# A macaron block on one core: routing steps one chunk later each, carries moved to ScalarE, blocks without GpSimd's drain

## The chip, the cores and the metric

One core of a Trainium2 chip runs the whole kernel. The metric is the device time of one execution in microseconds. The kernel before takes 1630.32 us, the median of three runs (1628.63 to 1634.74).

## What is computed

A block of three parts over 4096 tokens of 256 channels, all in 32-bit floats: half a mixture of experts, an attention with a decaying state, and half a mixture again with the same weights.

```python
x = x + 0.5 * ffn(layernorm(x))      # 15 experts, 3 per token, and one shared expert
x = x + attn(layernorm(x))
x = x + 0.5 * ffn(layernorm(x))

# ffn: comb = the three largest of softmax(x @ gate_w.T), scaled to the sum 1
h = einsum('td,efd->etf', xt, fc1_w) + fc1_b
a = gelu(h[..., F:]) * h[..., :F] * geglu_mult
y = einsum('etd,te->td', einsum('etf,edf->etd', a, fc2_w) + fc2_b, comb) + shared(xt)

# attn: shifted = the token before; five mixtures x + (shifted - x) * mus[i]
# give r, k, v, w, g; w = -exp(tanh(xw @ W_w1) @ W_w2 + b_w2); 16 heads
def step(S, inp):
    o_t = einsum('bhk,bhkv->bhv', r_t, S) + einsum('bhk,hk,bhk,bhv->bhv', r_t, u, k_t, v_t)
    S = exp(w_t)[..., None] * S + k_t[..., :, None] * v_t[..., None, :]
# o: normalised per head, scaled, times silu(g), times W_o
```

## The kernel before

Three phases follow one another: `phase_experts("m1")`, `phase_attention`, `phase_experts("m2")`, with `end_phase` between them (L109): it clears the semaphores and then meets all engines at a barrier. Every phase consists of blocks (`nc.Block()`), in which each of the five engines has a program of its own, written out in order; engines meet only through semaphores. At the end of a block each engine drains its work and all meet at a barrier; on GpSimd this drain also settles the DMAs that it generated.

An expert phase has two blocks. `route` walks over 8 chunks of 512 tokens (`NC`, `C`): `stats` and `scales` on VectorE and `deviation` on ScalarE give the layer norm's numbers, `norm` on ScalarE and GpSimd applies them, `turn_x` on TensorE turns the chunk, `turned` on ScalarE copies it, `scores` makes the gate's logits, `scored` copies them, `turn_s` turns them back, `find` on VectorE takes the three largest, `ranks` counts the tokens ahead of each in its expert by matmuls. `soften` and `shares` make the weights, `count`, `pads` and `place` the positions; GpSimd then scatters each token's row to its three places in device memory, one indirect DMA for each 128 rows (`send`, 96 and, in the first phase, 15 more for padding). Meanwhile TensorE computes the shared expert: `turn(c)` with four `fc1` and, for the chunk before, `fc2`, in split precision (high and low part; `ws1_low`, `x_low`, `a_low` on VectorE make low parts). `fold_shared` (L509 to L517) multiplies the shared expert's second matrix by its multipliers and splits it; it stood on VectorE after the first product of `turn(0)`. ScalarE stores each chunk's result.

`experts` then goes over 110 blocks of 128 rows, with the result of each added to device memory by an indirect DMA of GpSimd. In the second phase GpSimd adds two halves of the result at the end with four accumulating DMAs (L839).

The attention walks over 8 chunks of 512 tokens too, but with the steps of three to four chunks interleaved: `body(it)` of each engine is a list of `do(step, chunk, ...)`, an order written out by a planner. The recurrence takes 16 value channels of a head in turn: ScalarE's `repeat(n, v)` lays out v, TensorE's `spread` turns it into a PSUM bank (two of them, `psV`), VectorE's `recur` multiplies it by k (L1281) and scans (L1286), GpSimd's `read` multiplies the state by r (L1182), TensorE's `head_sums` adds up. `carry(n, b)` copies the last state of four channels ahead of the first place of the next chunk (L1273). `normalise` takes a reciprocal and multiplies (L1304, L1305), `scales` makes the layer norm's reciprocal and offset `nb` (L1240, L1241). `mus` and `mix` make the five mixtures, `mixed` on GpSimd completes them; `receptance`, `key`, `value`, `decay_1`, `decay_2` and `gate_x` project them. All of them and `turn_y`, `low_rank`, `turn_sums`, `turn_o`, `output` take turns in the four banks of `psA`.

Of the kernel before, what the change touches and what calls it, by code (L numbers as in the profile page):

```python
# [86 lines left out]
def macaron_kernel(nc, x, mu_x, W_x1, W_x2, x_biasT, W_r, W_w1, W_w2, b_w2, W_k, W_v, W_g, u, gn_w, gn_b,  # L87
# [4 lines left out]
    with ctx:  # L92
# [60 lines left out]
        def route(tag, x_src, w1, w2, sums):  # L153
# [17 lines left out]
            with ExitStack() as sc:  # L171
# [82 lines left out]
                block = sc.enter_context(nc.Block())  # L254

                @block.sync
                def _(sp):
# [35 lines left out]
                    sp.wait_ge(s_fold, 2)  # L293
# [18 lines left out]
                def _(pool):  # L312
# [69 lines left out]
                def _(dve):  # L382
# [126 lines left out]
                    def fold_shared():  # L509
                        dve.wait_ge(s_ws2, 32)  # L510
                        for k in range(KFS):
                            last = dve.tensor_scalar(ws2[:, k, :], ws2[:, k, :], gms[:, k:k + 1], None, ALU.mult)
                        ch.link(last)
                        dve.tensor_copy(ws2s[:, 0, :, :], ws2[:, :, :]).then_inc(s_fold, 1)
                        dve.wait_ge(s_fold, 1)
                        dve.tensor_tensor(ws2s[:, 1, :, :], ws2[:, :, :], ws2s[:, 0, :, :].bitcast(FP32),
                                          ALU.subtract).then_inc(s_fold, 1)  # L517

# [40 lines left out]
                    for c in range(NC + 3):  # L559
# [20 lines left out]
                    turn(0, (fold_shared, lambda: place(1), lambda: shares(1), lambda: place(2)))  # L580
# [7 lines left out]
                def _(act):  # L588
# [65 lines left out]
                    for c in range(NC + 2):  # L654
                        if c < NC:
                            deviation(c)
                        if c >= 2:
                            scored(c - 2)
                        if 1 <= c <= NC:
                            norm(c - 1)  # L660
                            turned(c - 1)
# [5 lines left out]
                        if c == NC - 1:  # L667
                            act.preload_act_table(ACT.Exp)
                        if c == NC:
# [1146 lines left out]
```

## Time and profile before

| what | us |
|---|---|
| median of three runs | 1630.32 |
| profiled execution | 1635.08 |
| its span, first to last instruction | 1633.4 |
| TensorE busy in the span | 1415.6 |
| VectorE busy | 893.1 |
| GpSimd busy | 895.1 |
| ScalarE busy | 822.8 |

The mean clock granted to TensorE is 0.918 of 2.4 GHz. The busy times are sums over the whole span. The phases differ in what they wait for, so the table tells only that TensorE works for most of the time; each stretch has to be read by itself. The routing block of the first phase ends at about 217 us, its experts at 562, the attention runs from 570 to 1051, the second routing to 1268, the second experts to 1605, and the accumulating DMAs end near 1630.

### The profile page before, as it was taken

To read this page: it belongs to the slowest core of one execution; us is meant where nothing else is said; L and a number is where in the kernel's file an instruction comes from. 1 tells how busy PE (TensorE), PEld (TensorE's weight loads), DVE (VectorE), ACT (ScalarE), POOL (GpSimd) and SP (SyncE) were. 2 spreads that over 40 slices of the span, in tenths; PEclk is the share of its full clock that TensorE was granted. 3 is DMA by queue.
4 is the path that set the end of the run, shared out by engine and by line. 5 is a ranking of instruction groups with operands and counts; after the bars stand their busy time and mean duration, and the time that the engine had idled before them with its cause. 6 is when DMAs were issued, how large, how long until landed. Compare 5 with 4: busy or idle time off the path is not lost. (4 is left out here: it accounts for less than half of the span.)

```text
span 1633.4 us, 29225 instructions
## 1 busy us (share of the span) xinstructions
PE 1415.6 (87%) x8822; PEld 1119.8 (69%) x8823; DVE 893.1 (55%) x2156; ACT 822.8 (50%) x1707; POOL 895.1 (55%) x737
## 2 busy tenths in 40 slices
PE   4699969999999639999999996367998899999992
PEld 3478869999999514454545544246787899999991
DVE  6864513333333226999999999358543233333330
ACT  4333436666666315555465453152343566666660
POOL 3377725555555425787777776125773355555552
PEclk9899979999999858988899998668999999999996
DMA  8365635555555341001111000324564455555555
GB/s 295 108 214 180 228 93 91 90 92 90 91 91 93 48 138 52 13 14 52 65 65 53 26 14 26 102 79 162 181 221 146 96 92 91 89 89 92 85 83 113
DMA packets 140475, 165.15 MB, mean 101 GB/s; under 512 B 20227, under 2 KB 124995, under 8 KB 139811
## 3 DMA queue, kind: packets, MB, share of 16 engines
q0 software_dynamic: 42192, 61.14, 21.4%
q1 hardware_dynamic: 89750, 94.57, 19.1%
q10 hardware_dynamic: 8448, 8.39, 1.5%
q8 instruction: 43, 0.70, 0.2%
q14 instruction: 42, 0.34, 0.1%
HBM read 88.38 MB, written 84.80 MB: 106 GB/s over the span
## 5 line engine op out<-in xcount | busy, mean ns | idle before, releaser
L936 PE MATMUL m_eph<-m_exT,m_ew1s 128*128 128x128 f32 x3520 | 432.0, 276 | 0.0
L936 PEld LDWEIGHTS m_eph<-m_exT,m_ew1s 128*128 128x128 f32 x3520 | 413.5, 193 | 0.4 <-issue 0.3
L898 DVE SCALAR_TENSOR_TENSOR m_eaT<-m_eph,m_ew1s,m_ege 128x128 f32<-128x128 f32 x440 | 134.2, 347 | 410.5 <-ACT m_ege L864 410.5
L830 POOL DMA_INDIRECT sum_scratch<-m_ey,m_esidx x110 | 170.9, 1553 | 177.2 <-DVE m_esidx L889 173.6
L864 ACT ACTIVATE m_ege<-m_eph,m_ew1s 128x128 f32<-128x128 f32 x440 | 137.4, 363 | 218.7 <-PE m_eph L936 218.6
L849 ACT ACTIVATE m_ew1s<-m_w 128x1028 f32 x220 | 233.0, 1059 | 25.2 <-issue 15.2
L362 POOL DMA_INDIRECT xg_scratch<-m_xg,m_pos x192 | 198.1, 1032 | 78.3 <-issue 58.2
L947 PE MATMUL m_epy<-m_w,m_eaT 128*128 x880 | 226.6, 380 | 0.0
L722 PE MATMUL m_ph<-m_xTs,m_ws1s 128*128 128x512 f32 x768 | 185.6, 400 | 10.9 <-DVE m_aT L547 10.9
L1182 POOL TENSOR_TENSOR t_P<-t_S,t_rT 128x512 f32<-128x512 f32 x128 | 162.1, 1274 | 56.3 <-DVE t_S L1286 42.4
L722 PEld LDWEIGHTS m_ph<-m_xTs,m_ws1s 128*128 128x128 f32 x768 | 146.6, 193 | 44.9 <-DVE m_aT L547 8.1
L1286 DVE TENSOR_TENSOR_SCAN t_S<-t_dec,t_S,t_psV 128x512 f32<-128x512 f32 x128 | 163.9, 1280 | 6.7
L947 PEld LDWEIGHTS m_epy<-m_w,m_eaT 128*128 128x128 f32 x880 | 150.0, 190 | 13.9
L830 POOL DMA_INDIRECT out_x<-m_ey,m_esidx x55 | 85.8, 1560 | 117.7 <-DVE m_esidx L889 112.5
L1159 POOL TENSOR_TENSOR t_xi<-t_tm,t_yT 128x512 f32<-128x512 f32 x80 | 88.8, 1117 | 73.2 <-DVE t_tm L1268 65.0
L830 POOL DMA_INDIRECT x_scratch<-m_ey,m_esidx x55 | 86.0, 1563 | 71.1 <-DVE m_esidx L889 68.2
L1673 PEld LDWEIGHTS t_psV<-ident,t_rep 128*128 128x128 f32 x512 | 60.1, 148 | 91.4 <-issue 70.3
L907 DVE TENSOR_SCALAR m_ey<-m_epy,m_eshare 128x256 f32<-128x256 f32 x220 | 104.6, 475 | 2.3 <-PE m_epy L947 2.3
L722 PE MATMUL m_py<-m_ws2s,m_aTs 128*128 128x256 f32 x768 | 104.8, 295 | 0.0
L1673 PE MATMUL t_psV<-ident,t_rep 128*128 128x128 f32 x512 | 86.4, 295 | 21.1 <-DVE t_S L1286 19.5
L926 PE MATMUL m_epT<-ident,m_exg 128*128 128x128 f32 x440 | 85.3, 276 | 18.8 <-DMA m_exg<-xg_scratch 18.8
L722 PEld LDWEIGHTS m_py<-m_ws2s,m_aTs 128*128 128x128 f32 x768 | 99.4, 196 | 0.0
(194 smaller groups left out, 1991.7 us busy)
## 6 DMA issues: line engine op xcount, KB each, us to landing
m_exg<-xg_scratch SPq DMA_DIRECT2D x220, 136.0 KB, 2.2
m_w<-in_fc_wT SPq DMA_DIRECT2D x30, 512.0 KB, 5.2
t_part<-sum_scratch SPq DMA_DIRECT2D x16, 512.0 KB, 5.8
m_w<-in_fc_wT SPq DMA_DIRECT2D x30, 256.0 KB, 6.5
m_xg<-in_x SPq DMA_DIRECT2D x8, 512.0 KB, 7.4
sum_scratch<-m_xr ACTq DMA_DIRECT2D x8, 512.0 KB, 5.2
x_scratch<-t_x SPq DMA_DIRECT2D x8, 512.0 KB, 2.9
t_xr<-x_scratch SPq DMA_DIRECT2D x8, 512.0 KB, 3.9
```

What stands on the lines that cost most here:

```text
L362: pool.indirect_dma_start(out=xg_dram[:, :], out_offset=bass.IndirectOffsetOnAxis(ap=idx, axis=0), in_=rows, in_offset=None).then_inc(s_sc ...
L722: last = pe.matmul(dst, left(i, n), right(j, n), start=start and t == 0, stop=t == len(terms) - 1)
L830: pool.indirect_dma_start(out=sums[b % 2][:, :], out_offset=bass.IndirectOffsetOnAxis(ap=sidx[b % R][:, 0:1], axis=0), in_=y[b % R][:, :], ...
L849: act.activation(w1s[q % R][:, :], w1[:, bass.ds(e * W1, W1)], ACT.Copy).then_inc(s_w1, 1)
L864: last = act.activation(ge[q % 2][:, f, :], ph[q % 2][:, KF + f, :], ACT.Gelu, bias=w1s[q % R][:, b1 + KF + f:b1 + KF + f + 1])
L898: last = dve.scalar_tensor_tensor(aT[q % 2][:, f, :], ph[q % 2][:, f, :], w1s[q % R][:, b1 + f:b1 + f + 1], ge[q % 2][:, f, :], ALU.add, A ...
L907: dve.tensor_scalar(y[q % R][:, :], py[q % 2][:, :], share[q % R][:, 0:1], None, ALU.mult).then_inc(s_ysb, 1)
L936: last = pe.matmul(ph[q % 2][:, f, :], w1s[q % R][:, k * 2 * F + f * P:k * 2 * F + (f + 1) * P], xT[q % 2][:, k, :], start=k == 0, stop=k ...
L947: last = pe.matmul(py[q % 2][:, :], aT[q % 2][:, k, :], w2[:, bass.ds(e * (KF * D) + k * D, D)], start=False, stop=k == KF - 1)
L1182: pool.tensor_tensor(Pr[v % 8][:, :], St[:, v, 0:C], rT[n % 2][:, :], ALU.mult).then_inc(S["P"], 1)
L1286: dve.tensor_tensor_scan(St[:, v, 1:C + 1], dec[n % 2][:, :], psV[v % 2][:, :], St[:, v, 0:1], ALU.mult, ALU.add).then_inc(S["S"], 1)
L1673: last = pe.transpose(psV[v % 2][:, i * P:(i + 1) * P], rep[v % 4][:, i, :], ident[:, :])
```

## The change

- `route`: scores, their turning, `find` and `ranks` come one chunk later each than before on ScalarE, TensorE and VectorE; `ws1_low` and `x_low(0)` come earlier; TensorE starts the shared expert with one `fc1` ahead of the last two `ranks`.
- `fold_shared` goes from VectorE to GpSimd, ahead of the scatters; who waited for its two steps now waits for six.
- The blocks of `route` and `experts` end without GpSimd's drain; the attention's block keeps it. The first `end_phase` is dropped, the second stays.
- Attention: `carry` goes from VectorE to ScalarE, the product of `normalise` to GpSimd (`normalised`), the offset of the layer norm to GpSimd (`offset`) with a negated mean from ScalarE (`nm`). All five orders are new: `gate_x`, `bonus_sum` and others stand elsewhere among the `spread`s, and the steps use other banks of `psA` (the mixtures, the decay, the bonus sum and the output in banks 1 to 3, the rest in banks 0 and 1), with waits to match.

The core of the diff, eight columns of indentation taken off:

```diff
 # route and experts
-        block = sc.enter_context(nc.Block())
+        block = sc.enter_context(nc.Block(no_gpsimd_drain=True))
 # route, SyncE ahead of the loads of fc2_wT
-            sp.wait_ge(s_fold, 2)
+            sp.wait_ge(s_fold, KFS + 2)
 # route, GpSimd, after the normalisations and ahead of the scatters
+            pool.wait_ge(s_ws2, 32)
             pool.wait_ge(s_normp, NC)
+            for k in range(KFS):
+                pool.tensor_scalar(ws2[:, k, :], ws2[:, k, :], gms[:, k:k + 1], None, ALU.mult).then_inc(s_fold, 1)
+            pool.wait_ge(s_fold, KFS)
+            pool.tensor_copy(ws2s[:, 0, :, :], ws2[:, :, :]).then_inc(s_fold, 1)
+            pool.wait_ge(s_fold, KFS + 1)
+            pool.tensor_tensor(ws2s[:, 1, :, :], ws2[:, :, :], ws2s[:, 0, :, :].bitcast(FP32),
+                               ALU.subtract).then_inc(s_fold, 1)
+            pool.wait_ge(s_fold, KFS + 2)
             pool.wait_ge(s_norma, NC)
 # route, VectorE
-            for c in range(NC + 3):
+            for c in range(NC + 4):
                 if c < NC:
                     stats(c)
                 if 1 <= c <= NC:
                     scales(c - 1)
-                if c >= 3:
-                    find(c - 3)
-                if c == 1 and first:
+                if c >= 4:
+                    find(c - 4)
+                if c == 2 and first:
                     split_bias()
-                if c == 7:
+                if c == 6:
+                    ws1_low()
+                if c == 8:
+                    x_low(0)
                     soften(0)
-                if c == 8:
+                if c == 10:
                     shares(0)
-                    ws1_low()
-                if c == 9:
-                    x_low(0)
...
-            turn(0, (fold_shared, lambda: place(1), lambda: shares(1), lambda: place(2)))
+            turn(0, (lambda: place(1), lambda: shares(1), lambda: place(2)))
 # route, ScalarE
-            for c in range(NC + 2):
+            for c in range(NC + 3):
                 if c < NC:
                     deviation(c)
-                if c >= 2:
-                    scored(c - 2)
+                if c == NC - 1:
+                    act.preload_act_table(ACT.Exp)
                 if 1 <= c <= NC:
                     norm(c - 1)
-                    turned(c - 1)
+                if 2 <= c < NC + 2:
+                    turned(c - 2)
+                if c >= 3:
+                    scored(c - 3)
...
-                if c == NC:
+                if c == NC + 1:
                     soft_part(0)
 # route, TensorE
             def turn(c):
                 pe.wait_ge(s_xlo, c + 1)
+                if c == 0:
+                    pe.wait_ge(s_wlo, 1)
                 for f in range(KFS):
                     fc1(c, f)
+                    if f == 0 and c == 0:
+                        ranks(NC - 2)
+                        ranks(NC - 1)
...
-            for c in range(NC):
-                turn_x(c)
-                if c:
-                    turn_s(c - 1)
-                scores(c)
-                if c >= 3:
-                    ranks(c - 3)
-            turn_s(NC - 1)
-            for c in range(NC - 3, NC):
-                ranks(c)
-            pe.wait_ge(s_wlo, 1)
+            for c in range(NC + 2):
+                if c < NC:
+                    turn_x(c)
+                if 1 <= c <= NC:
+                    scores(c - 1)
+                if c >= 2:
+                    turn_s(c - 2)
+                if c >= 4:
+                    ranks(c - 4)
 # attention
-        steps = range(-2, NC + 4)
+        steps = range(-5, NC + 2)
 # attention, GpSimd
+            def offset(n):
+                pool.wait_ge(S["rs"], n + 1)
+                after(pool, S["y"], n)
+                pool.tensor_tensor(nb[:, :], nm[:, :], rs[:, :], ALU.mult).then_inc(S["nb"], 1)
+            def normalised(n):
+                pool.wait_ge(S["gs"], n + 1)
+                o_h = o[:, :, :].rearrange("p i (h v) -> p (i h) v", v=DV)
+                pool.tensor_tensor(o_h, o_h, bcast(gs[:, :], 2, DV), ALU.mult).then_inc(S["on"], 1)
 # attention, VectorE
-                scales(sd, mv, rs, nb, S["rs"])
+                dve.reciprocal(rs[:, :], sd[:, :]).then_inc(S["rs"], 1)
...
-            def carry(n, b):
-                after(dve, S["P"], 16 * (n - 1) + 4 * b + 4)
-                dve.tensor_copy(St[:, 4 * b:4 * b + 4, 0:1],
-                                St[:, 4 * b:4 * b + 4, C:C + 1]).then_inc(S["ca"], 1)
...
-                ch.link(dve.reciprocal(gs[:, :], gv[:, :]))
-                dve.tensor_tensor(o_h, o_h, bcast(gs[:, :], 2, DV), ALU.mult).then_inc(S["on"], 1)
+                after(dve, S["on"], n)
+                dve.reciprocal(gs[:, :], gv[:, :]).then_inc(S["gs"], 1)
 # attention, ScalarE
             def deviation(n):
                 load(ACT.Sqrt)
                 act.wait_ge(S["st"], n + 1)
+                after(act, S["nb"], n)
+                act.activation(nm[:, :], mv[:, :, 0], ACT.Copy, scale=-1.0)
...
+            def carry(n, b):
+                if n == 0:
+                    act.wait_ge(S["cst"], 4)
+                after(act, S["P"], 16 * (n - 1) + 4 * b + 4)
+                act.activation(St[:, 4 * b:4 * b + 4, 0:1], St[:, 4 * b:4 * b + 4, C:C + 1],
+                               ACT.Copy).then_inc(S["ca"], 1)
 # attention, TensorE, body
+                do(mus, it + 3, 1, 0)
+                do(spread, it + 2, 6)
+                do(gate_x, it + 2)
+                do(spread, it + 2, 7)
+                do(mus, it + 3, 2, 0)
+                do(mus, it + 3, 1, 1)
+                do(bonus_sum, it + 2)
+                do(spread, it + 2, 8)
+                do(receptance, it + 3)
...
 # the end of macaron_kernel
 phase_experts("m1", x.rearrange("a t d -> (a t) d"), sums_dram)
-end_phase()
 phase_attention()
```

## Rows read from the trace of the kernel before

**Rows 1.** stretch, us; busy PE, PEld, DVE, ACT, POOL; clock; DMA share; GB/s.

```profile
4.83:60.16 55.33, 28.41 (x242) 19.21 (x242) 40.11 (x223) 24.08 (x44) 10.03 (x23) 0.90 0.62 203
60.16:101.00 40.84, 34.37 (x166) 27.41 (x164) 35.69 (x80) 15.30 (x22) 29.14 (x28) 0.96 0.59 200
101.00:213.24 112.24, 109.28 (x639) 95.30 (x638) 48.25 (x84) 39.32 (x58) 85.40 (x84) 0.97 0.58 204
629.90:987.00 357.10, 341.54 (x1423) 175.65 (x1422) 340.55 (x432) 195.64 (x301) 267.79 (x208) 0.91 0.12 40
1056.85:1111.87 55.02, 27.34 (x242) 18.50 (x242) 38.11 (x218) 24.08 (x44) 9.33 (x20) 0.66 0.28 91
```

**Rows 2.** the same view, one period of the attention.

```profile
784.30:835.80 51.50, 50.20 (x211) 26.50 (x210) 49.92 (x66) 28.49 (x45) 39.37 (x30) 0.90 0.16 52
```

**Rows 3.** timeline of one routing round, second phase: start, us, instruction, [idle <- releaser].

```profile
1071.95 1.08 ACT L597 ACTIVATE m_xg<-m_xg,m_nb,m_rs 128x256 f32<-128x256 f32 x2
1073.09 1.97 PE L688 MATMUL m_ph<-ident,m_xg 128*128 128x128 f32 x8 [1.37 <-ACT m_xg L597]
1076.17 1.08 PE L697 MATMUL m_psS<-m_w,gate 128*32 128x128 f32 x16 [0.90 <-ACT m_w L603]
1077.49 1.08 ACT L597 ACTIVATE m_xg<-m_xg,m_nb,m_rs 128x256 f32<-128x256 f32 x2
```

**Rows 4.** groups by line, VectorE, first front: busy, mean ns | idle before, releaser.

```profile
L407 DVE COPY m_w<-m_py 128x60 f32<-128x60 f32 x8 | 1.7, 218 | 9.2 <-PE m_py L704 9.1
```

**Rows 5.** timeline of VectorE, first phase, first and last step of fold_shared.

```profile
65.91 1.16 DVE L512 TENSOR_SCALAR m_w<-m_w,m_gms 128x256 f32<-128x256 f32 x4
67.99 1.23 DVE L516 TENSOR_TENSOR m_ws2s<-m_w,m_ws2s 128x1024 fp32r<-128x1024 f32 x1
```

**Rows 6.** groups by line, GpSimd, one period of the attention.

```profile
L1182 POOL TENSOR_TENSOR t_P<-t_S,t_rT 128x512 f32<-128x512 f32 x16 | 20.5, 1288 | 5.9 <-DVE t_S L1286 3.7 <-issue 2.2
L1172 POOL TENSOR_TENSOR t_bo<-t_v,t_cs 128x1024 f32<-128x1024 f32 x1 | 1.9, 1933 | 0.0
```

**Rows 7.** timeline and stretch: the seam from routing to experts, first phase.

```profile
210.74 0.96 POOL L362 DMA_INDIRECT xg_scratch<-m_xg,m_pos  x1 [0.30 <-issue]
216.00:217.00 1.00, 0.00 (x0) 0.00 (x0) 0.00 (x0) 0.00 (x0) 0.00 (x0) 0.83 0.79 264
222.79 3.28 SPq L821 DMA_DIRECT2D m_exg<-xg_scratch  x6
```

**Rows 8.** the same seam in the second phase.

```profile
1267.00:1268.00 1.00, 0.00 (x0) 0.00 (x0) 0.00 (x0) 0.00 (x0) 0.00 (x0) 0.98 0.87 292
1268.73 2.24 SPq L821 DMA_DIRECT2D m_exg<-xg_scratch  x5
```

**Rows 9.** the seam from the experts to the attention.

```profile
561.00:562.00 1.00, 0.00 (x0) 0.00 (x0) 0.00 (x0) 0.00 (x0) 0.00 (x0) 0.50 0.51 78
569.96 0.30 POOL L1128 MEMSET t_headsum<- 128x240 f32 x1 [10.15 <-POOLq L109]
```

**Rows 10.** GpSimd's first instruction after the attention.

```profile
1052.81 0.16 POOL L320 IOTA m_iota_e<- 128x15 f32 x1 [12.83 <-POOLq L109]
```

**Rows 11.** the last stretch with transfers.

```profile
1628.00:1630.00 2.00, 0.00 (x0) 0.00 (x0) 0.00 (x0) 0.00 (x0) 0.00 (x0) 0.50 0.72 147
```

**Rows 12.** groups by line, VectorE, one period of the attention.

```profile
L1273 DVE COPY t_S<-t_S 128x4 f32<-128x4 f32 x4 | 3.6, 902 | 0.0
L1305 DVE TENSOR_TENSOR t_o<-t_o,t_gs 128x1024 f32<-128x1024 f32 x1 | 1.2, 1224 | 0.0
L1241 DVE SCALAR_TENSOR_TENSOR t_nb<-t_mv,t_rs 128x4 f32<-128x4 f32 x1 | 0.8, 790 | 0.0
```

**Rows 13.** two stretches of 4 us in the same period.

```profile
796.00:800.00 4.00, 2.96 (x8) 1.62 (x9) 4.00 (x5) 1.73 (x3) 1.04 (x1) 0.61 0.40 135
800.00:804.00 4.00, 4.00 (x11) 1.29 (x12) 3.33 (x5) 1.13 (x1) 3.22 (x4) 0.50 0.00 0
```

**Rows 14.** one tile's instructions, t_S: min/median/max ns, first and last start.

```profile
L1273 DVE COPY t_S<-t_S x4: 147/884/1692, 788.5 to 823.1; 128x4 f32<-128x4 f32 x4
```

More of the change, by code:

```diff
@@ L507, in fill @@
                                                  ALU.mult).then_inc(s_routed, 1)
[L509 to L517, printed above, removed]
                     def fold(lo, hi):
@@ L793, in experts @@
                 b1 = KD * 2 * F
-                block = sc.enter_context(nc.Block())
+                block = sc.enter_context(nc.Block(no_gpsimd_drain=True))
                 def word_of(eng, h, w):
@@ new lines, in body @@
+                        do(read, it + 2, 7)
+                        do(mixed, it + 3, 1, 1)
+                        do(mixed, it + 3, 2, 0)
+                        do(mixed, it + 3, 2, 1)
+                        do(normalised, it + 1)
+                        do(offset, it + 4)
+                        do(read, it + 2, 8)
+                        do(mixed, it + 3, 3, 1)
+                        do(mixed, it + 3, 3, 0)
+                        do(bonus, it + 3)
+                        do(read, it + 2, 9)
@@ new lines, in body @@
+                        do(mixed, it + 3, 4, 1)
+                        do(mixed, it + 3, 4, 0)
+                        do(read, it + 2, 10)
+                        do(read, it + 2, 11)
+                        do(gated, it + 1)
+                        do(read, it + 2, 12)
+                        do(read, it + 2, 13)
+                        do(read, it + 2, 14)
+                        do(read, it + 2, 15)
+                        do(weigh, it + 2)
+                        do(read, it + 3, 0)
@@ L1221, in _ @@
+                        do(read, it + 3, 1)
+                        do(read, it + 3, 2)
+                        do(read, it + 3, 3)
+                        do(read, it + 3, 4)
+                        do(mixed, it + 4, 0, 0)
+                        do(mixed, it + 4, 0, 1)
+                        do(read, it + 3, 5)
                     for it in steps:
@@ new lines, in body @@
+                        do(carry, it + 4, 1)
+                        do(deviation, it + 5)
+                        do(repeat, it + 3, 12)
+                        do(repeat, it + 3, 13)
+                        do(keep_k, it + 4)
+                        do(repeat, it + 3, 14)
+                        do(norm, it + 5)
+                        do(repeat, it + 3, 15)
+                        do(keep_v, it + 4)
+                        do(repeat, it + 4, 0)
+                        do(affine, it + 2)
@@ L1522, in _ @@
+                        do(repeat, it + 4, 6)
+                        do(repeat, it + 4, 7)
+                        do(carry, it + 4, 2)
+                        do(square, it + 3)
+                        do(carry, it + 4, 3)
+                        do(carry, it + 5, 0)
+                        do(repeat, it + 4, 8)
                     for it in steps:
@@ new lines, in body @@
+                        do(key, it + 3)
+                        do(spread, it + 2, 10)
+                        do(mus, it + 3, 4, 1)
+                        do(head_sums, it + 2, 0)
+                        do(spread, it + 2, 11)
+                        do(value, it + 3)
+                        do(spread, it + 2, 12)
+                        do(mus, it + 3, 4, 0)
+                        do(turn_o, it + 1)
+                        do(spread, it + 2, 13)
+                        do(decay_1, it + 3)
```

411 lines of the change are left out of this document (187 added, 224 removed).

## The prediction

> **What bounds the kernel now.** I read the page's slices first, then the busy time of each stretch between the phases, then the groups by line of one attention period, the timeline of one routing chunk, and last the seams between phases. The numbers add to 1633.4 us of span; the profiled execution took 1635.1 us, 4.8 over the median of 1630.3. The sum is made against 1635.1 and 4.8 is taken off at the end.
>
> Five kinds of stretch [rows 1] make up nearly all of it. (a) The routing fronts: in 55.3 and 55.0 us TensorE is busy 28.4 and 27.3, VectorE 40.1 and 38.1. Nobody is full, so a chain of hand-overs sets the pace. (b) The first 41 us of the shared expert: VectorE 35.7 of 40.8 busy, TensorE 34.4. (c) The rest of it, TensorE 109 of 112. (d) The expert blocks, where the page's slices show TensorE at 9 tenths and more throughout; the change touches only their seams. (e) The attention: 357 us for seven periods, VectorE 341 busy, TensorE 342. One period is 51.5 us with VectorE 49.9 busy, TensorE 50.2 and GpSimd 39.4 [rows 2]. Two engines stand at the limit there. The reader is to see that in (e) relieving VectorE alone runs into TensorE soon, while in (a) no engine forbids a faster pace.
>
> **Part 1, the routing front.** Before, ScalarE normalises chunk c, TensorE turns it, ScalarE copies it, TensorE makes scores, ScalarE copies those, and only then stands the next normalisation in ScalarE's order. One round goes from 1071.95 to 1077.49, 5.5 us [rows 3]: five links, none full. The change takes scores, their turning and `find` one chunk later each, so a round has only its engines' work: VectorE's is the longest. VectorE waited 15.2 us in the first front (55.3 less 40.1) and 16.9 in the second [rows 1]; 9.2 us of the first stand ahead of the copy that opens `find` [rows 4]. Those are the most that can come back. Less the fill: the four rounds that now pass before the first `find` still have to wait for links like those of rows 3, some 4 us (estimate). I take 11 us in each front, bounds 5 and 15.
>
> The folding of the shared second matrix (`fold_shared`) leaves VectorE for GpSimd. On VectorE it ran from 65.91 to 69.22, 3.3 us in stretch (b) [rows 5]. TensorE's idle there, 6.5 us (40.8 less 34.4), bounds what can be returned; I take 3 in each phase, bounds 0 and 6. On GpSimd the fold costs more: its nearest row is 1.9 us for a 1024-wide product [rows 6] against VectorE's 1.2, so about 2 x 3.3 = 7 us. It stands after the normalisations and ahead of the scatters, while GpSimd waits for positions: 10.0 of 55.3 us busy in the front [rows 1]. Queued behind it are all scatters, and SyncE's loads of the second expert matrices and TensorE's first `fc2` wait for its last result. With 45 us of cover all that is hidden; without cover it would push the scatters 7 us.
>
> Part 1 is so worth 14 us on TensorE's path in each routing phase. In the first phase GpSimd ends nearly together with TensorE (last scatter 211.7, store landed 217.0 [rows 7]) and gets the 11 of the front only, not the fold's 3. Its last transfer then lands at about 204 (211.7 + 3 - 11), TensorE's store at 203 (217.0 - 14): first phase 13, second 14. Bounds 5 to 19 each.
>
> **Part 2, the seams.** Ending a block without GpSimd's drain and dropping the first `end_phase`. From the routing of phase one to its experts: transfers are over by 217.0 and SyncE's first load is at 222.79, 5.8 us later; GpSimd had scattered until 211.7 [rows 7]. In phase two the same seam takes 0.8 us, 1267.9 to 1268.73 [rows 8]; there GpSimd had stopped some 20 us before, so its drain was under cover. The difference, 5.0 us, is my price of the uncovered drain; nothing in phase two. From experts to attention: transfers over by 562.0, first instruction 569.96, 8.0 us [rows 9], with both a drain and a second barrier with its clearing. What is left should be the 0.8 of rows 8, so 7 us (bounds 5 and 7.2). The attention's own block keeps its drain; GpSimd idles 12.8 us there [rows 10], which covers it even if it now has all the earlier scatters to settle. At the end the last transfer is over by about 1629.5 [rows 11] and the span ends at 1633.4: of 3.9 us I take 2, bounds 0 and 3. Seams together 14, bounds 9 and 15.
>
> **Part 3, the attention.** From VectorE go, per chunk: four carries (3.6 us; mean 902 ns for 4 elements a partition), the broadcast product of `normalise` (1.2) and the offset (0.8) [rows 12]. That is 5.6 of 51.5 us, and two waits of VectorE on itself. Floor by VectorE: 45.9 us. Both ends of the carries' price are in the trace: 4 x 0.15 if unstretched [rows 14], and 3.6 as measured; since they are gone altogether the row's figure counts. ScalarE takes the carries and one more small copy, 28.5 us busy of 51.5 before [rows 2], some 1.5 more: covered. GpSimd takes the product (1.9, priced by `t_bo` [rows 6]) and the offset, 39.4 to about 41.7: covered on average.
>
> The new waits: the offset goes VectorE, GpSimd, ScalarE where it went VectorE, ScalarE; behind GpSimd's wait stand reads of the state, behind ScalarE's a normalisation that is a whole chunk ahead of its use, so it costs nothing while GpSimd is in time. TensorE's gate projection now comes after the seventh spreading and after the collecting of the chunk before, and GpSimd's first mixture of the next chunk waits for it, with reads behind it; GpSimd's 12 us of slack per period (51.5 less 39.4) cover a wait of some 6. Receptance, key and value share one pair of PSUM banks and hand them over by ScalarE's copies; I price that inside the 48.5. SyncE's steps only change their count, and `store_x1` stays behind the same sum.
>
> TensorE decides what is left. It is busy 50.2 of 51.5 us at a granted clock of 0.90 [rows 2], the mean of 2.4 GHz and of a stretch at 1.2 GHz, which comes once in the period and begins where TensorE idled for 1.0 of 4 us [rows 13]. A tenth of 51.5 is lost to it, so its work at full clock is about 45. Floor by TensorE: 45 with the clock always up, 50.2 with the dip unchanged. I take a period of 48.5, half-way between the common floor of 46 and the 51 where nothing is gained, since neither order of queues is free of idling. That is 3.0 us seven times, 21. At the tail, after the last recurrence, the moved product is on the only chain and costs 1.9 for 1.2, with one hand-over more: 1 lost. Part 3: 20 us, bounds 0 and 38 (5.6 x 7 less 1).
>
> A rule of the Trainium skill bears on the carries (SBUF — State Buffer, Who interferes with whom): GpSimd and VectorE share a pair of ports, and a VectorE copy in its fast mode or with two SBUF inputs holds it, or waits, for a whole instruction. By that rule the 902 ns are waits for GpSimd, and the trace agrees, as they run from 147 ns to 1692 [rows 14]. The same rule speaks against the folding on GpSimd beside VectorE's `find`; by it the time would come out as in rival two.
>
> **Sum.** 13 + 14 + 14 + 20 = 61. 1635.1 - 61 = 1574; less 4.8, 1569.
>
> **The rivals.**
> One: TensorE keeps its dip and bounds the attention at 50.2. For it: 50.2 busy in rows 2. Against: the dip comes after idling, and less waiting on VectorE means less idling. The attention gives 7 x 1.3 - 1 = 8 in place of 20: 1581. The skill's page TensorE: Matmul & The Clock Gate (A second HAM failure mode: psum-queue depth-cycling) says that short idles between groups of matmuls are enough to bring the lower clock; the trace agrees in rows 13.
> Two: GpSimd's fold, some 7 us of long instructions, holds VectorE in each front as GpSimd's other work holds the carries. For it: the stretched carries of rows 12 and 14. Against: most front instructions of VectorE are short or read PSUM, and the chain left it 15 us of slack. 14 less: 1583.
> Three, slower: the carry closes a ring. Each carry now waits in ScalarE's order for a read of GpSimd, behind it stand the copies that feed TensorE's spreading, which feeds VectorE's recurrence, whose results GpSimd reads. If GpSimd is late, VectorE, which formerly only lost 3.6 us, stops. The other parts give 41, so this must cost 42 and more, over seven periods 6 us each beyond today's 51.5, that is each of four carries holding VectorE 3 us (12 less the 5.6 saved). Then the attention is 45 us longer and the kernel at 1634. It decides from the point where GpSimd's reads trail the scans by more than ScalarE's lead. Against: 5.9 us of GpSimd's idle per period lies ahead of its reads, 3.7 of it waiting for a scan [rows 6], so today it is ahead, not behind.
> Four: the change does not do what it says in the attention: the new order stalls as much as the old one (0), and the drain's work turns up at the next barrier. 61 - 20 - 5 = 36: 1594.
>
> **Chances.** Forecast 0.60 (own range 1555 to 1580), rival one 0.17, two 0.09, four 0.09, three 0.03; the remaining 0.02 is better than the forecast's range. With bounds added (best 15 + 38 + 38 = 91, but not all together), the range is 1548 to 1599. Half a per cent, 8 us, is about what a measurement can tell from no change: faster than 1622 gets 0.95, within it 0.03, slower 0.02.
>
> **What would show it.** Right, if the first front ends (TensorE's unbroken row of `m_ph` matmuls) some 11 us or more earlier; if the seam after the first routing is under 1.5 us and that into the attention too; if the distance of two `t_dl` instructions is near 48.5, VectorE has no `t_S` copy, and TensorE's clock in the attention is above 0.93. Wrong, if GpSimd's rows show the fold after 50 us, if the wait for `m_ppos` grows, if `t_rep` on ScalarE waits behind a carry for `t_P`, or if VectorE idles over 4 us a period on `t_psV`.

## The result, and the profile after

The changed kernel takes 1589.44 us (median of 4 runs, 1587.4 to 1590.9) against 1631.02 for the kernel before beside it (1628.63 to 1634.74): 41.6 us less, ratio 0.9723 with a 95% interval of 0.9691 to 0.9756 (the two medians alone give 0.9745). The profiled execution has a span of 1587.7 us against 1633.4, 45.7 less. The prediction was 1569 us. The time lies in the outer range of 1548 to 1599, but outside the 1555 to 1580 that the forecast gave itself, and nearer to rivals one, two and four (1581, 1583, 1594) than to the forecast. Of the 20 us above its middle 15.3 are missing in the spans; the other 4.8 are what the prediction took off because the profiled execution before was so much slower than the median, and the changed kernel's profiled one (1589.4) is not.

The time by stage, each measured between two instructions that both traces have (the first expert load of SyncE, the first instruction of GpSimd in the attention and in phase two):

| stage | before | after | gained | predicted |
|---|---|---|---|---|
| start to first expert load | 222.8 | 210.5 | 12.3 | 18 (13 front and shared expert, 5 seam) |
| experts one, and seam | 347.2 | 339.7 | 7.4 | 7 |
| attention | 482.8 | 468.4 | 14.5 | 20 |
| routing two to first expert load | 215.9 | 205.4 | 10.5 | 14 |
| experts two and end | 364.7 | 363.7 | 1.0 | 2 |

One trace each is a rough measure of the attention as a whole. With the old attention code it takes 482.8, 479.2 and 474.9 us in three traces (before, and front_only and seams_only below), so some 8 us of such a difference can be chance; the mean of four periods in its middle agrees better (51.4, 51.4, 51.3).

**Seams.** The first timeline rows of each stage after the change: start, us, instruction, [idle <- releaser].

```profile
207.37 0.96 POOL L362 DMA_INDIRECT xg_scratch<-m_xg,m_pos  x1 [0.31 <-issue]
210.49 8.98 SPq L824 DMA_DIRECT2D m_exg<-xg_scratch  x7
550.24 0.30 POOL L1132 MEMSET t_headsum<- 128x240 f32 x1 [2.61 <-POOLq L784]
1018.60 0.16 POOL L320 IOTA m_iota_e<- 128x15 f32 x1 [11.59 <-POOLq L109]
1224.00 3.33 SPq L824 DMA_DIRECT2D m_exg<-xg_scratch  x6
```

The stretches ahead of the two seams (us; busy PE, PEld, DVE, ACT, POOL; clock; DMA share; GB/s):

```profile
209.00:210.00 1.00, 0.00 (x0) 0.00 (x0) 0.00 (x0) 0.00 (x0) 0.00 (x0) 0.50 0.42 139
549.00:550.00 1.00, 0.00 (x0) 0.00 (x0) 0.00 (x0) 0.00 (x0) 0.00 (x0) 0.50 0.17 24
```

Transfers still run in both last microseconds, so each next stage begins under 1.3 us after its data has landed, where it was 5.8 and 8.0 us in [rows 7, 9]. The drain that is gone did not start with the landing of the data but with GpSimd's last scatter: from that one's end to the first load it is 11.1 us in all three traces whose routing block keeps the drain (before, front_only, attn_only), and 2.2 here. GpSimd's idle time ahead of phase two fell from 12.8 [rows 10] to 11.6: the drain's work did not turn up at the barrier that was left (in seams_only, below, it is 13.0, with the old attention).

**Front.** Stretches of the two fronts and the shared expert, to be laid beside [rows 1]:

```profile
4.83:49.03 44.20, 24.46 (x231) 17.28 (x232) 36.97 (x189) 24.06 (x44) 17.04 (x29) 0.87 0.84 275
49.03:90.00 40.97, 33.92 (x173) 26.86 (x170) 35.85 (x103) 14.79 (x21) 24.94 (x22) 0.97 0.46 156
90.00:204.87 114.87, 110.00 (x640) 95.93 (x640) 50.34 (x89) 39.95 (x59) 88.37 (x88) 0.97 0.59 203
1022.64:1066.48 43.84, 25.10 (x232) 17.96 (x232) 34.90 (x184) 24.07 (x44) 16.39 (x26) 0.73 0.42 137
```

TensorE's first shared-expert matmul stands at 49.03 instead of 60.11, and 47.9 us into phase two instead of 59.0: 11.1 us earlier in both, VectorE's idle time in the front down from 15.2 to 7.2 us. But TensorE's last one ends at 204.87 instead of 213.23, only 8.4 earlier: in the 41 us after the front VectorE is as busy as it was (35.85 against 35.69), although the fold has left it. It now does there what the front formerly did. The scatters of GpSimd show the same from the other side:

```profile
37.55 3.64 POOL L368 TENSOR_SCALAR m_w<-m_w,m_gms 128x256 f32<-128x256 f32 x4 [0.17 <-POOL m_xg L338]
41.25 1.07 POOL L370 CAST m_ws2s<-m_w 128x1024 fp32r<-128x1024 f32 x1
42.41 2.35 POOL L372 TENSOR_TENSOR m_ws2s<-m_w,m_ws2s 128x1024 fp32r<-128x1024 f32 x1
58.67 1.26 POOL L362 DMA_INDIRECT xg_scratch<-zero,m_ppos  x1 [13.91 <-DVE m_ppos L477]
41.47 0.94 DVE L430 TENSOR_TENSOR m_w<-m_w 128x60 f32<-128x60 f32 x1
42.44 2.40 DVE L431 TENSOR_TENSOR m_w<-m_w 128x60 bf16<-128x60 f32 x1
```

GpSimd's fold is over at 44.8, 14 us before the scatters, which start 5.0 us earlier than before (63.64) and end 3.4 us earlier, at 208.33. The first expert load follows 2.2 us behind that end, while TensorE had stopped at 204.87: the scatters, not TensorE, end the stage now (where its store does, in seams_only and fold_back, the load is 4.5 us behind TensorE, here 5.6). The last two rows are VectorE's: in every other round of the search L430 and L431 take 0.22 us, here, beside GpSimd's fold, 0.94 and 2.40. Each ends within 0.1 us of the end of the GpSimd instruction beside it (42.32 and 44.76). The same pair with the same durations stands in phase two, at 1058.91 and 1059.88: 2.9 us lost in each front. By the Trainium skill (SBUF — State Buffer, Who interferes with whom) a VectorE instruction with two inputs in SBUF contends with a GpSimd instruction that reads SBUF; the trace agrees, these two rows are such instructions.

**Attention.** Four periods of either kernel, from the first residual (`t_xr`) to the fifth. First the kernel before, then the changed one:

```profile
729.41:935.17 205.76, 198.98 (x842) 103.67 (x841) 199.91 (x256) 113.91 (x176) 156.59 (x121) 0.92 0.16 52
```

```profile
711.63:909.97 198.34, 192.23 (x841) 100.41 (x840) 182.02 (x234) 111.37 (x192) 162.74 (x129) 0.97 0.16 54
```

A period went from 51.4 to 49.6 us. VectorE's work fell by 4.5 us a period (49.98 to 45.5), but its idle time rose from 1.5 to 4.1. The waits of VectorE and GpSimd in the same stretch of the changed kernel (us in total, times, longest):

```profile
DVE t_tm L1278 <- POOL t_xi L1168: 11.2, 4, 2.9
POOL t_xi L1168 <- PE t_psA L1550: 15.8, 4, 4.0
```

and their place in one period:

```profile
769.20 1.20 DVE L1298 TENSOR_TENSOR t_o<-t_psA,t_bo 128x1024 f32<-128x1024 f32 x1
770.67 3.66 PE L1550 MATMUL t_psA<-t_xi,t_wg 128*128 128x512 f32 x8
774.48 2.14 POOL L1168 TENSOR_TENSOR t_xi<-t_tm,t_yT 128x512 f32<-128x512 f32 x2 [3.84 <-PE t_psA L1550]
775.67 0.75 DVE L1278 SCALAR_TENSOR_TENSOR t_tm<-t_psA,t_xb,t_dl 128x512 f32<-128x512 f32 x1 [2.69 <-POOL t_xi L1168]
```

VectorE's collecting lets TensorE start the gate projection, GpSimd's first mixture waits for its end, and VectorE's next mixture waits for GpSimd: a handover once round three engines, in which VectorE stands 2.8 us a period. The dip of TensorE's clock shrank: 0.92 became 0.97. The clock was not what held the changed period, as its last one of these four shows:

```profile
860.57:909.97 49.40, 47.47 (x211) 24.52 (x210) 45.57 (x60) 27.89 (x48) 40.69 (x33) 1.00 0.16 54
```

At the full clock it still took 49.4 us, with TensorE 47.5 busy; the other three, at 0.97, took 49.4 to 49.9.

### The profile page after: what moved, and what is told of

Read it like the earlier page. It is cut to its first block and busy times, and to the rows that moved or that the text cites. A ratio compares the mean times of both kernels' runs of the same rounds, so it can differ in the third digit from the quotient of the medians.

```text
span 1587.7 us, 29246 instructions
## 1 busy us (share of the span) xinstructions
PE 1398.8 (88%) x8822; PEld 1110.6 (70%) x8823; DVE 858.3 (54%) x2096; ACT 818.5 (52%) x1740; POOL 924.8 (58%) x765
## 5 line engine op out<-in xcount | busy, mean ns | idle before, releaser
L722 PEld LDWEIGHTS m_ph<-m_xTs,m_ws1s 128*128 128x128 f32 x768 | 146.5, 194 | 47.6 <-DVE m_aT L546 10.6
L950 PEld LDWEIGHTS m_epy<-m_w,m_eaT 128*128 128x128 f32 x880 | 150.0, 190 | 13.9
```

Of the source, the lines that this page charges most:

```text
L722: last = pe.matmul(dst, left(i, n), right(j, n), start=start and t == 0, stop=t == len(terms) - 1)
L950: last = pe.matmul(py[q % 2][:, :], aT[q % 2][:, k, :], w2[:, bass.ds(e * (KF * D) + k * D, D)], start=False, stop=k == KF - 1)
```

## The experiments

Twelve kernels. "Gain" is against the median of the kernel before as measured beside each (1630.9 us for the first four, 1635.0 for carry_back, pe_less and dve_less, 1632.1 for act_fold, norm_back and pool_less2, 1631.2 for the last two); the changed kernel's own is 41.6. As the kernel before varies by 4 us among these sets, and the changed kernel was not measured again in them, a difference from 41.6 of 4 us or less shows nothing by itself. Period and clock are those of four periods of the attention, as above.

| kernel | median us | gain | ratio, 95% interval | period | clock |
|---|---|---|---|---|---|
| seams_only | 1614.7 | 16.2 | 0.9910 (0.9885 to 0.9934) | | |
| front_only | 1617.7 | 13.2 | 0.9919 (0.9901 to 0.9937) | | |
| attn_only | 1621.9 | 9.1 | 0.9951 (0.9931 to 0.9970) | 49.6 | 0.97 |
| fold_back | 1584.4 | 46.5 | 0.9713 (0.9695 to 0.9732) | 49.7 | 0.98 |
| act_fold | 1581.5 | 50.6 | 0.9689 (0.9663 to 0.9715) | 49.7 | 0.98 |
| carry_back | 1605.6 | 29.4 | 0.9832 (0.9801 to 0.9863) | 52.1 | 0.98 |
| norm_back | 1600.4 | 31.8 | 0.9802 (0.9773 to 0.9831) | 51.2 | 0.97 |
| pe_less | 1569.1 | 65.9 | 0.9617 (0.9584 to 0.9650) | 47.8 | 0.96 |
| dve_less | 1584.7 | 50.3 | 0.9703 (0.9672 to 0.9734) | 49.0 | 0.98 |
| pool_less2 | 1584.5 | 47.6 | 0.9708 (0.9682 to 0.9735) | 49.6 | 0.97 |
| swap | 1592.7 | 38.4 | 0.9760 (0.9737 to 0.9784) | 51.7 | 0.93 |
| both | 1585.8 | 45.4 | 0.9724 (0.9702 to 0.9746) | 51.7 | 0.93 |

### Each part alone

```
seams_only (before, and of the change only):
-  block = sc.enter_context(nc.Block())                       (routing, experts)
+  block = sc.enter_context(nc.Block(no_gpsimd_drain=True))
-  end_phase()                                     (behind the first phase_experts)
front_only: before, with all other lines of phase_experts as changed
attn_only:  before, with phase_attention as changed
```

> The kernel before with nothing changed but the ends of the routing and expert blocks (no drain of GpSimd) and the dropped first end_phase. By the prediction 14 us faster than before (bounds 9 to 15): 5.0 at the seam from the first routing to its experts, 7 into the attention, 2 at the end. The rival (the drain's work turns up at the next barrier, the attention block's own end) gives some 9, with GpSimd's idle time before the second phase grown from 12.8 us.

> The kernel before with the routing part alone: scores, turning and search one chunk later, and the folding of the shared second matrix on GpSimd. By the prediction 13 + 14 = 27 us faster. The reading of the changed kernel's trace says 18: in phase two 10.5, and in phase one only some 7.5, because there GpSimd's row of scatters, which starts only 5 us earlier, ends after TensorE. If the seams had eaten part of the front's gain in the full change, it would show here as more than 18.

> The kernel before with the attention part alone. By the prediction 20 us faster. By the changed kernel's trace 13 to 14: its period is 49.5 us against 51.2 by the distance of the scans, seven times, and a little at fill and tail. If the three parts are independent, the three single runs add up to the 41.6 us measured between the medians.

The seams alone gained 16.2 for the predicted 14 (bounds 9 to 15). The front alone gained 13.2 instead of 27, even less than the 18 read from the changed kernel. Its first seam shows why: the last scatter and the first load of front_only,

```profile
206.34 0.96 POOL L362 DMA_INDIRECT xg_scratch<-m_xg,m_pos  x1 [0.30 <-issue]
218.41 0.82 SPq L824 DMA_DIRECT2D m_exg<-xg_scratch  x2
```

are again 11.1 us apart, so with the drain phase one gains only what the scatters gain, 4.4 us (222.8 to 218.4), although TensorE ends 10.7 us earlier. The attention alone gained 9.1 by the medians, while its runs spread over 9 us (1616.4 to 1625.7) and the profiled one was the fastest: there the attention was 20.2 us shorter than in the trace of the kernel before, 12.3 shorter than in that of seams_only. The three gains add to 38.5, and the whole change gained 41.6: the medians show no loss of one part to another. By stage the front and the seams help each other in phase one: 4.4 us for the front alone, 6.1 for the seams alone, 12.3 together. With the drain kept, the changed kernel's load would stand at 208.3 + 11.1 = 219.4 (estimate) instead of 210.5, so the drain is worth 8.9 us there and not the 5.0 of the kernel before.

### Where the folding belongs

```
fold_back (from the changed kernel):
-  pool: 4 tensor_scalar, tensor_copy, tensor_tensor on ws2, ws2s
+  def fold_shared(): ...                        (VectorE, as before)
-  turn(0, (lambda: place(1), ...
+  turn(0, (fold_shared, lambda: place(1), ...
act_fold (from the changed kernel; ScalarE, ahead of soft_part(1)):
+  for k in range(KFS):
+      act.activation(ws2[:, k, :], ws2[:, k, :], ACT.Copy, scale=gms[:, k:k + 1])
+  act.activation(ws2s[:, 0, :, :], ws2[:, :, :], ACT.Copy)
   VectorE keeps the subtraction, at fold_shared's place
```

> The changed kernel with fold_shared back on VectorE, at its old place ahead of place(1); all else as changed. If the fold's 3.3 us of VectorE count as the prediction priced them (3 in each phase), it is 6 us slower than the changed kernel. If GpSimd's long instructions beside the search cost VectorE as much as they relieve it (rival two), it is equal or faster. If in phase one the scatters set the end, phase one loses only what the scatters are held up by (the first m_ppos), 0 to 3, and phase two up to 3.

> The changed kernel with the folding's four products and its rounding copy on ScalarE, ahead of the second exponential, and its subtraction on VectorE after place(0). ScalarE idles 8.4 us there in the kernel with the fold back on VectorE, and the five instructions take some 3 us (estimate from ScalarE's 1.06 for a copy of the same size), so they are hidden; VectorE is left with 1.22 of the 3.3 us, and none of its instructions in the search is stretched, since GpSimd stands still. If VectorE's own work sets the start of the first layer's row: 2 us in each phase better than with the whole fold on VectorE, 9 us better than the changed kernel, 1580. If the gain came only from GpSimd standing still: as with the fold back, 5 better, 1584.

Folding on VectorE, where it was, gains 4.9 us more than the change does, and with its products on ScalarE 9.0. TensorE's first shared-expert matmul stands at 45.42 with fold_back, and at 48.2 to 49.1 in the seven kernels with GpSimd's fold and all of the change's front. The two routing stages of the table above take 411.6 us together with fold_back, and 413.7 to 415.9 in those seven: 2.1 to 4.3 us. With the fold on ScalarE they take 407.8 (act_fold) and 408.0 (both). The scatters start at 55.27 with fold_back instead of 58.67, so GpSimd's own fold held them up too, by way of VectorE's search. With act_fold the search runs unstretched and ScalarE takes the fold in a gap (groups of VectorE from 30 to 60 us: busy us, mean ns; then ScalarE's timeline):

```profile
L421 DVE TENSOR_TENSOR m_w<-m_w 128x60 f32<-128x60 f32 x6 | 1.3, 220 | 0.2
L422 DVE TENSOR_TENSOR m_w<-m_w 128x60 bf16<-128x60 f32 x6 | 1.3, 220 | 0.2
```

```profile
44.94 1.69 ACT L669 ACTIVATE m_w<-m_w,m_gms 128x256 f32<-128x256 f32 x4
46.67 1.06 ACT L671 ACTIVATE m_ws2s<-m_w 128x1024 fp32r<-128x1024 f32 x1
53.43 0.40 ACT L608 ACTIVATE m_w<-m_w 128x240 f32<-128x240 f32 x1 [5.70 <-DVE m_w L434]
```

Lines are one kernel's own: L421 and L422 here are L430 and L431 above. ScalarE still waits 5.7 us after the fold: it costs nothing there. Swap and both, below, are the same pair, measured side by side, and differ by 6.9 us. So GpSimd's fold is a loss against ScalarE's, shown by medians side by side, and against VectorE's, by 2 to 4 us in the traces; and act_fold beats both given kernels.

### What goes back to VectorE in the attention

```
carry_back (from the changed kernel): the four carry(n, b) from ScalarE
to VectorE, behind recur 10, recur 11, shifted and recur 3 of a period
norm_back (from the changed kernel):
-  dve.reciprocal(gs[:, :], gv[:, :]).then_inc(S["gs"], 1)
+  ch.link(dve.reciprocal(gs[:, :], gv[:, :]))
+  dve.tensor_tensor(o_h, o_h, bcast(gs[:, :], 2, DV), ALU.mult).then_inc(S["on"], 1)
-  do(normalised, it + 1)                        (GpSimd)
```

> The changed kernel with the four carries a chunk back on VectorE, at their old places between the scans. By the prediction's price 3.6 us a period are given back, of which all would count if VectorE bounded: 25 us slower. VectorE now idles 4 us a period; if that idle time takes them up (TensorE or GpSimd at the limit) the kernel is 0 to 5 us slower. If the carries shrink to 0.15 us each, as ScalarE's take 0.20, it is equal or faster.

> The changed kernel with normalise's broadcast product back on VectorE, in one piece with its reciprocal. GpSimd loses 1.94 us of 40.7 a period, VectorE gains 1.2 to 45.8 + 1.2. If GpSimd's lateness holds VectorE (its 2.7 us wait for a mixture), the period falls by up to 1.9: up to 13 us faster. If VectorE's work counts as in the run with the carries back (2.1 us of period for 2.4 us of work), 1 us a period slower, 7 in all. If TensorE holds, no change within 3 us.

Both cost: 2.5 and 1.6 us a period, 12.2 and 9.8 us in gain. The groups of four periods, VectorE's carries in carry_back and its product in norm_back (busy us, mean ns | idle):

```profile
L1283 DVE COPY t_S<-t_S 128x4 f32<-128x4 f32 x16 | 11.4, 711 | 0.0
```

```profile
L1310 DVE TENSOR_TENSOR t_o<-t_o,t_gs 128x1024 f32<-128x1024 f32 x4 | 6.4, 1608 | 0.1
```

The same carry takes ScalarE 195 ns (median of one tile's instructions in the changed kernel):

```profile
L1459 ACT ACTIVATE t_S<-t_S x16: 192/195/212, 717.3 to 882.4; 128x4 f32<-128x4 f32 x16
```

VectorE's work in a period is 45.5 us as changed, 48.2 with the carries, 47.2 with the product, and the period follows it nearly one to one: 49.6, 52.1, 51.2. The wait for GpSimd's mixture stayed at 3.0 and 2.9. VectorE's idle time did not take the work up; that it is a wait at a fixed place is the likely reason. One thing stays open: carry_back's period, 52.1 us, is longer than the 51.4 of the kernel before, although its VectorE works 48.2 us and not 50.0. So the new orders and banks cost something beside the moved work, or give room only with it; no run has them alone.

### Less work on one engine at a time

```
pe_less:    gate_x and output sum over k = 0 only          (TensorE -3.65 us a period)
dve_less:   xx[:, 0:1], xr[:, 0:2], bn_stats of 2 of 4     (VectorE -2.05)
pool_less2: zT[:, 0:1], bo[:, 0:2]; rest set to 0 once     (GpSimd -2.1)
```

> The changed kernel with half of TensorE's gate and output projections left out of the attention (the second half of the summed channels), so its output is not the reference's. In the changed kernel's trace these matmuls take 3.7 and 3.6 us of a period of 49.5, so half is 3.65 us. TensorE was busy 48.4 of 49.85 us there. If TensorE bounds the attention: the period falls by 3 or more, to 46, 20 to 25 us faster than the changed kernel. If VectorE's chain with GpSimd bounds it (VectorE waits 2.7 us a period for a mixture of GpSimd, which waited 3.8 for the gate projection): that one wait shortens by at most 1.8, 7 to 12 us faster. If only VectorE's own work counts: no change.

> The changed kernel with part of VectorE's work left out of the attention: half of the shifted sum, half of the residual, two of four statistics a chunk, so its output is not the reference's. By rows 0.65 + 0.6 + 0.8 = 2.05 us less of VectorE's 45.8 us a period. If VectorE's work bounds the attention, the period falls by 2, 14 us in all. If TensorE or GpSimd's lateness bounds it, no change (within 3 us).

> The changed kernel with half of two products of GpSimd left out of the attention (the gated output and the weighed bonus; the left-out halves hold zeros), so its output is not the reference's: by rows 2.35 and 1.93 us, so 2.1 us less of GpSimd's 40.7 us a period, nothing less elsewhere. If GpSimd's lateness holds VectorE, the period falls by 1 to 2 us, 7 to 14 us in all. If TensorE bounds it, no change (within 2 us).

Four periods and the wait for the mixture, pe_less:

```profile
703.70:894.84 191.14, 183.15 (x793) 91.95 (x792) 181.07 (x233) 111.15 (x192) 162.76 (x129) 0.96 0.17 56
```

```profile
DVE t_tm L1278 <- POOL t_xi L1168: 4.3, 4, 1.1
```

dve_less:

```profile
711.38:907.25 195.87, 190.60 (x841) 99.25 (x840) 176.36 (x226) 111.36 (x192) 160.65 (x129) 0.98 0.17 54
```

pool_less2:

```profile
710.82:909.36 198.54, 192.52 (x840) 100.03 (x840) 180.20 (x234) 111.41 (x192) 155.32 (x129) 0.97 0.16 54
```

Taking 3.65 us from TensorE shortened the period by 1.8 us. That is the half of the gate projection that stood in the handover: VectorE's wait fell by as much, from 2.8 to 1.1. The half of the output projection is of the same size, and no run separates the two. The whole kernel, though, came out 20.3 us faster than the changed one (1569.1 against 1589.4), which the expectation had given to a bound by TensorE. The traces put 18.9 us of it into the attention: 14.2 into the seven distances between the chunks' first scans (3.5 into the first, 1.7 to 2.0 into each other), the rest into the last chunk, the start and the tail. Taking work from GpSimd gave nothing in the period (49.6); the 6 us of the median lie outside of the four periods (in the traces 1.6 us in phase two's routing and 1.9 in the attention, where kernels with the same code differ as much) and are not claimed. Both products stand behind the key projection in GpSimd's order, so the run tells nothing of the row of instructions between the gate projection and the key projection, which comes up again below. Taking 1.4 us from VectorE (45.5 to 44.1 busy) gave 0.6 in the period and 4.7 in the whole kernel. TensorE was then busy 47.65 of 48.97. So two things probably stand close behind one another: the chain with the handover in it, and TensorE's own work. Added VectorE work counts nearly whole, removed VectorE work less than half.

### Filling the wait, a miss

```
swap, in VectorE's order (both: the same on act_fold):
-  do(mix, it + 1, 1, 0)
   do(recur, it, 6)
+  do(mix, it + 1, 1, 0)
   do(variance, it - 1)
```

> The changed kernel with two neighbours swapped in VectorE's order: recur(it, 6) ahead of mix(it + 1, 1, 0). Theory of the ring: VectorE stands 2.9 us a period before that mixture, for GpSimd's first mixture, which waits 4.0 us for TensorE's gate projection; the sixth spreading is done before the gate projection starts, so its product and scan (0.7 + 1.3 us) can fill the stand. Then VectorE's wait falls from 2.9 to about 0.9 and the period from 49.6 to 47.7; TensorE, busy 48.1 of 49.6, may stop it at 48.2. 10 to 13 us faster than the changed kernel, 1577. If TensorE's work were the bound already: no change.

> The same swap, on the kernel with the folding on ScalarE (act_fold). If the two act in different stages and are independent, 8 us of the one and 10 to 13 of the other: 1568 to 1571, faster than every kernel so far. If the swap gains nothing, as act_fold, 1581.5.

No gain: swap is 3 us behind the changed kernel, which alone shows nothing, but its periods are 2.1 us longer, and both, with the same periods, is 4.3 us slower than act_fold. Waits over four periods of swap, and one place in it:

```profile
DVE t_tm L1278 <- POOL t_xi L1168: 4.0, 4, 1.1
DVE t_psV L1286 <- PE t_psV L1691: 14.3, 18, 2.7
PE t_psA L1550 <- issue: 7.7, 4, 1.9
```

```profile
787.57 2.92 PE L1550 MATMUL t_psA<-t_xi,t_wk 128*128 128x512 f32 x4 [1.92 <-issue]
```

```profile
885.00:889.00 4.00, 2.08 (x10) 1.12 (x8) 3.46 (x12) 1.67 (x6) 4.00 (x5) 0.80 0.37 131
889.00:893.00 4.00, 4.00 (x8) 1.64 (x7) 3.88 (x6) 0.62 (x2) 3.22 (x3) 0.50 0.00 0
893.00:897.00 4.00, 4.00 (x12) 0.70 (x10) 2.62 (x3) 2.59 (x5) 0.49 (x2) 0.50 0.02 4
```

The wait was filled as expected, 2.8 to 1.0 us. Then VectorE waited 3.6 us a period for spreadings, where it had waited 0.2. GpSimd's queue behind the gate projection did not get shorter: from that projection's end to TensorE's key projection, with eight GpSimd instructions between, it is 10.5 us in the changed kernel (774.3 to 784.8) and 10.1 in swap (777.5 to 787.6). TensorE, served earlier with everything else, now stood idle 1.9 us ahead of each key projection, and in each of the four periods its clock fell to 1.2 GHz in that idle time or within 1.3 us behind it. It stayed there for 30.7 us of the four periods, against 10.2 in the changed kernel. The key's four matmuls took 2.5 to 3.8 us in swap; in the changed kernel they took 1.9 and 2.0 at the full clock, and 3.0 and 3.2 where its lower stretches fell on them. The four periods of swap are 51.2, 50.1, 51.4 and 54.0 us at clocks of 0.93, 0.97, 0.93 and 0.87. The Trainium skill (TensorE: Matmul & The Clock Gate, A second HAM failure mode: psum-queue depth-cycling) says short idles between groups of matmuls suffice to bring the lower clock; these rows agree. That the clock alone made swap slower than the changed kernel was not separated by a run: at equal clock (0.97) its period was 50.1 against 49.4 to 49.9. The 20.5 us more at half the clock could cost at most 10.3 in four periods, 2.6 each (estimate), and 2.1 were lost.

## Why the prediction was right, and where not

**Right.** The direction of all three parts, and the seams in size: 5.8 us became 0.9, 8.0 became under 1.3, worth 16.2 alone for 14. The front's chain of hand-overs: 11.1 us earlier in each phase for the predicted 11, with VectorE's idle time as the source. The fold's own 7 us on GpSimd under cover of the wait for `m_ppos`: it took 7.2 us and ended 13.9 us ahead of the first scatter; the size was partly luck, as 1.9 against 1.2 on 3.3 us gives 5 and not 7. The clock of the attention above 0.93: 0.97. No ring through the carries: TensorE's longest wait for one of ScalarE's copies ahead of a spreading was 0.8 us at a weight load and 0.4 at a matmul, and of the two moves that were taken back the carries' counts most (2.5 us a period against 1.6). That the time fell into the outer range is owed to the range's width: nearly every miss below goes the same way.

**Wrong: what the fold returns.** "I take 3 in each phase." The runs show the other sign: the move costs, since GpSimd's long instructions stretch two short ones of VectorE by 2.9 us in the search, and TensorE's first matmul stands 3.6 us later than in fold_back. That is rival two's mechanism (priced at 7 us a phase, in truth 2.9 of stretching), and it was given 0.09. The argument against it, that "most front instructions of VectorE are short or read PSUM", was no argument for these two: a short one can wait for a whole long one. The step after it failed with it: TensorE ended 8.4 and 10.6 us earlier, not 14, for VectorE, as busy in the 41 us behind the front as before, still had to finish search, counts and positions there.

**Wrong: that GpSimd gets the whole front.** The working let the scatters end 11 us earlier, at 200.7, and the last of them land at 204. They start 5.0 and end 3.4 us earlier, as `m_ppos` hangs on VectorE's last searches, not on the start of TensorE's row. They now end after TensorE (208.33 against 204.87), and the next load hangs on them.

**Mis-sized: the drain.** 5.0 us was read as the price of the drain behind the landing of TensorE's last store. It runs from the last scatter instead, 11.1 us to the next load wherever it was kept, and 5.0 is what TensorE's store left uncovered of it in the kernel before. Alone that made no difference (6.1 us gained at this seam, 1.0 of them TensorE's earlier end). Together with the front it hid part of the miss on the scatters: by stage the first seam and front gained 12.3 us for 18, and would have gained only 3.4 with the drain kept (estimate, 222.8 less 219.4).

**Wrong: that slack covers a wait.** "GpSimd's 12 us of slack per period (51.5 less 39.4) cover a wait of some 6." GpSimd's wait for the gate projection was 4.0 us, and VectorE's order had a mixture behind it, so 2.8 us of it came through. The slack of an engine is of use only to what is queued on it; who waits for that engine inherits the wait. VectorE's idle time so took back 2.6 of the 4.5 us of which it was relieved.

**Mis-sized: TensorE's floor.** I took 45 us by multiplying 50.2 with the clock of 0.90. But the busy time did not shrink in proportion: at 0.97 TensorE was busy 48.1 us a period, at 0.98 in dve_less 47.65, and in the period shown above, at 1.00, 47.5. The floor by TensorE was between 47 and 48, not 45, the common floor so no longer VectorE's 46, and the period came to 49.6 instead of 48.5. The tail's loss of 1 did not show: from the last scan to phase two it is 30.2 us for 31.3, and the old code has 30.6 and 30.7 in two other traces.

Of the 15 us missing in the spans (61 predicted, 45.7 found) 5.7 lie in phase one, 3.5 in phase two's routing, 5.5 in the attention, 1.0 at the end, and the seam into the attention gave 0.4 more. These stage figures carry the chance of one trace each, most of all the attention's.

## What to carry to other kernels

Before moving work to an idle engine, look at what runs beside it: a GpSimd instruction of 2 us can hold a VectorE instruction of 0.2 us, and ScalarE's gap took the same work for nothing. Where an engine idles at one fixed place, find the handover there before counting that idle time as room: here added work lengthened the period nearly one to one, and a swapped neighbour filled the wait without a gain. Ask of each wait at a seam when it began: a drain that is half hidden today comes out in full when what hides it gets faster. And letting TensorE run ahead can give it a pause with a slower clock at it, as in swap.

## What was not expected of the hardware

Two VectorE instructions of 0.22 us took 0.94 and 2.40 us beside GpSimd's fold, with the same values in both phases and in another kernel (swap). With GpSimd's drain it was 11.1 us from the end of the last scatter to the next block's first load in three kernels, within 0.02 us of one another, whether TensorE ended before or after that scatter. A copy of 4 elements a partition took 711 ns in the mean on VectorE (145 at its shortest) and 195 in the median on ScalarE in the same stage. In swap, with 1.9 us of idle time ahead of the key projection, TensorE's clock then stood at 1.2 GHz for the 8 us shown. In whole periods of the changed attention and of swap TensorE's busy time was 47.5 us at a granted clock of 1.00, 47.8 to 48.4 at 0.97 and 51.7 at 0.87: it grew by 9%, not by the 15% of the clock.
